# Attention values as plain fp32 products on the loaded contexts, in place of three split products

**Profile.** One profiled execution on the slowest core, in us unless ns is written; L12 is line 12 of the kernel. 1 busy time (PEld: TensorE's weight loads), 2 busy tenths in 40 slices (PEclk: granted clock), 3 DMA queues, 4 the chain that ended last, 5 costly groups with the idle time before them and its releaser, 6 DMA issues.

```text
span 709.3 us, 12340 instructions
## 1 busy us (share of the span) xinstructions
PE 691.5 (97%) x4162; PEld 607.1 (86%) x4162; DVE 451.1 (64%) x890; ACT 311.1 (44%) x508; POOL 378.0 (53%) x416
## 2 busy tenths in 40 slices
PE   7999999999999999999999999999999999999997
PEld 4779877878887789989999999999999999999996
DVE  4764456555667765677557666666666666656756
ACT  2355334654445554335444534453445344534431
POOL 5734335555555636636555465655744835755521
PEclk9999999999999999999999999999999999999999
DMA  8264037656661025202022022020120220211001
GB/s 296 91 221 120 1 102 191 161 136 196 173 181 47 1 90 210 89 1 89 16 75 89 0 90 85 4 89 23 65 89 0 89 89 0 89 53 37 1 1 52
DMA packets 41862, 60.82 MB, mean 86 GB/s; under 512 B 9864, under 2 KB 31240, under 8 KB 41440
## 3 DMA queue, kind: packets, MB, share of 16 engines
q1 hardware_dynamic: 41824, 60.33, 27.7%
HBM read 51.37 MB, written 8.94 MB: 85 GB/s over the span
## 4 chain that ended last, share of the span: by engine, by line
PE 79%; DMA 1%; ACT 1%; issue 1%; DVE 1%; POOL 1%; SPq 1%; DVEq 0%; POOLq 0%; ACTq 0%
PE bank L1626 27%; PE bank L1989 19%; PE bank L1964 17%; PE bank L1759 3%; PE bank L1801 3%; PE bank L1775 3%; PE bank L1942 2%; PE bank L1785 2%; DMA q_dram<-qhl 1%; ACT prob L833 1%; PE bank L2092 1%; PE bank L1670 0%; PE bank L1810 0%; PE bank L1913 0%; PE bank L1766 0%
## 5 line engine op out<-in xcount | busy, mean ns | idle before, releaser
L689 POOL TENSOR_TENSOR wlo<-raw,whi 128x512 fp32r<-128x512 f32 x28 | 37.9, 1354 | 149.0 <-ACT whi L986 149.0
L1008 ACT ACTIVATE hhi<-hidw 128x896 fp32r<-128x896 f32 x56 | 53.1, 949 | 117.5 <-PE bank L1989 112.9
L1626 PE MATMUL bank<-qhl,whi 128*128 128x448 f32 x352 | 100.8, 367 | 0.0
L1481 DVE TENSOR_TENSOR hlo<-hidw,hhi 128x896 fp32r<-128x896 f32 x56 | 66.9, 1194 | 44.3 <-ACT hhi L1008 44.3
L1473 DVE TENSOR_TENSOR hidw<-bank,sg 128x448 f32<-128x448 f32 x112 | 69.5, 622 | 36.8 <-PE bank L1626 36.7
L1464 DVE TENSOR_TENSOR sg<-bank,kept 128x448 f32<-128x448 f32 x112 | 69.2, 618 | 34.9 <-PE bank L1964 34.7
L1245 DVE CUSTOM_DVE_ANT_0 scored<-bank,mbias 112x375 f32<-112x375 f32 x128 | 65.1, 546 | 30.9 <-PE bank L1759 29.0
L1989 PE MATMUL bank<-hhi,wlo 128*128 128x448 f32 x224 | 82.2, 367 | 0.0
L1989 PE MATMUL bank<-hlo,whi 128*128 128x448 f32 x224 | 81.9, 366 | 0.0
L1989 PE MATMUL bank<-hhi,whi 128*128 128x448 f32 x224 | 81.9, 366 | 0.0
L1626 PEld LDWEIGHTS bank<-qhl,whi 128*128 128x128 f32 x352 | 65.5, 188 | 6.4 <-DVE hid L1374 0.4
(11 more groups left out here) (238 smaller groups left out, 1654.5 us busy)
## 6 DMA issues: line engine op xcount, KB each, us to landing
keys<-k_dram SPq DMA_DIRECT2D x48, 188.0 KB, 3.3
raw<-gate SPq DMA_DIRECT2D x16, 512.0 KB, 4.5
raw<-up SPq DMA_DIRECT2D x16, 512.0 KB, 5.4
raw<-down SPq DMA_DIRECT2D x16, 512.0 KB, 6.2
k_dram<-khl SPq DMA_DIRECT2D x16, 376.0 KB, 3.0
cwb<-cw_dram SPq DMA_DIRECT2D x1, 3584.0 KB, 11.0
qm<-q_dram SPq DMA_DIRECT2D x48, 56.0 KB, 2.5
wsq<-square SPq DMA_DIRECT2D x4, 512.0 KB, 11.5
```

Source lines behind the costliest of these rows:

```text
L689: pool.tensor_tensor(down_pair(wlo, n), down_raw(n), down_pair(whi, n).bitcast(F32), ALU.subtract).then_inc(d_lo, 1)
L1008: act.activation(hhi[:, c, :].rearrange("p (h t) -> p h t", h=2), hidw[:, 2 * c:2 * c + 2, :], ACT.Copy)\
L1481: dve.tensor_tensor(hlo[:, c, :].rearrange("p (h t) -> p h t", h=2), hidw[:, 2 * c:2 * c + 2, :], hhi[:, c, :].bitcast(F32).rearrange("p ( ...
L1626: last = mm(o, w, m, start=i == 0, stop=i == n - 1)
```

**Starting point.**

| what | before |
|---|---|
| time, median of 3 runs | 711.26 us (710.68 to 711.68) |
| time of the profiled execution | 711.11 us |
| span of the profiled execution | 709.3 us |
| PE busy | 691.5 us, 97% |
| PE weight load busy | 607.1 us, 86% |
| DVE busy | 451.1 us, 64% |
| ACT busy | 311.1 us, 44% |
| POOL busy | 378.0 us, 53% |
| PE on the chain that ended last | 79% |

**Task.**

```python
x = x + _L0_attn_ref(_layernorm(x), ...)                 # x: (8, 112, 256)
x = x + _L0_xattn_ref(_layernorm(x), ctx, ctx, mask, Wq, bq, Wk, bk, Wv, bv)   # ctx: (8, 375, 256)
x = x + _L0_ffn_ref(_layernorm(x), ...)                  # 8 experts, 256 -> 1024 -> 256

def _L0_xattn_ref(q, k, v, mask, Wq, bq, Wk, bk, Wv, bv):
    qh = _head_split(q @ Wq.T + bq)                      # 16 heads of 16
    kh = _head_split(k @ Wk.T + bk)
    vh = _head_split(v @ Wv.T + bv)
    scores = einsum('bhqd,bhkd->bhqk', qh, kh) / 4
    probs = softmax(where(mask == 0, -inf, scores))
    return einsum('bhqk,bhkd->bhqd', probs, vh)
```

**Change tried.** The value calls of batches 2 to 7 become the two plain fp32 matmuls that batches 0 and 1 already use, on `cxt` and on the loaded weight `wsq`. The split of the value weight (one operation of ACT and one of POOL) and its semaphore go. The split of the contexts stays, as the keys use it, and so do its two buffers.

```diff
-        wvhi, wvlo = (w[:, KB * D:2 * KB * D].rearrange("p (k f) -> p k f", k=KB) for w in (whi, wlo))
...
             add_value_bias(0)
-            pool.wait_ge(wv_ready, 1)
-            pool.tensor_tensor(wvlo, wsq[:, W_V, :, :], wvhi.bitcast(F32), ALU.subtract).then_inc(wv_ready, 1)
...
             value_out(1, 1, 6)
-            act.activation(wvhi, wsq[:, W_V, :, :], ACT.Copy).then_inc(wv_ready, 1)
...
                     pe.wait_ge(v_out, NK + 1)
-                if b >= 2:
-                    ts = slice(t * KT, (t + 1) * KT)
-                    pe.wait_ge(wv_ready, 2)
-                    three_passes([bank[0:KT, vbank, 0:D]],
-                                 [[(cxhi[b % 2][:, n, ts], cxlo[b % 2][:, n, ts], wvhi[:, n, :], wvlo[:, n, :])
-                                   for n in range(KB)]]).then_inc(v_done, 1)
-                    return
                 for n in range(KB):
                     ins = mm(bank[0:KT, vbank, 0:D], cxt[b % 2][:, n, t * KT:(t + 1) * KT], wsq[:, W_V, n, :],
                              start=n == 0, stop=n == KB - 1)
```

More of the change, by code:

```diff
@@ L266, in decoder_layer @@
             sem, ("st_done", "exp_done", "pv_done", "oT_out", "o_turned", "o_step", "o_read", "o_out"))
-        att_consts, wk_ready, wv_ready, ctx_high, ctx_ready = map(sem, ("att_consts", "wk_ready", "wv_ready", "ctx_high", "ctx_ready"))
+        att_consts, wk_ready, ctx_high, ctx_ready = map(sem, ("att_consts", "wk_ready", "ctx_high", "ctx_ready"))
         q_shift, q_high, p_added, passed = sem("q_shift"), sem("q_high"), sem("p_added"), sem("passed")
```

**Effect.** New time over old: 1.0029, so close to no change.

The changed kernel takes 713.35 us (median of 8 runs, 712.68 to 716.18) against 711.53 us for the kernel before beside it (8 runs, 710.68 to 713.25). The ratio is 1.0029, 95% interval 1.002 to 1.0038: slower by about 1.4 to 2.7 us. The forecast was 713.0 us in a range of 712.0 to 714.1 us.

The account below looks back on a forecast made before the run. PE was taken to bound the attention where the change acts; 1.8 us from batches 3, 5, 6 and 7 plus 0.06 us from batch 2 made about +1.9 us, forecast 713.0 us, range 712.0 to 714.1 us.

Parts of the forecast that it names:

- The cost of a call: Value calls on PE: plain takes 4 x 0.217 = 0.87 us against 0.72 us split, 0.15 us dearer each.
- The sum built on it, 1.9 us: Whole attention: 1.8 us from batches 3, 5, 6 and 7 plus 0.06 us from batch 2, about +1.9 us.
- the counter case: Attention: other engines catch up, two of four paying batches are absorbed too, giving 712.2 us; chance of within 0.2% was 0.25.
- That batch 2 and batch 4 would be nearly free: PE's waits of 0.39 us for POOL and 1.11 us for DMA absorb 0.45 us each, leaving 0.06 and nothing.
- That the other four batches would pay 0.45 us each, 1.8 us in all,: Values of batches 3, 5, 6 and 7 stand in stretches PE sets and pay in full, 4 x 0.45 = 1.8 us.
- the 0.06 us forecast for batch 2: Batch 2's values: what is left of 0.45 us after PE's 0.39 us wait for POOL's low part.
- That ACT and POOL would give nothing back: Removing the weight's split gains nothing: POOL waits 2.36 us for ACT's transposed maxima, ACT 0.72 us for PE's value rows.

**Why the prediction was right, and where a size was off.**

**The main cause.** The kernel became slower, 713.35 us against 711.53 us (+1.4 to +2.7 us), because PE bounds the attention and a value call on plain fp32 operands costs it 0.87 us where the six products of the split cost 0.72 us. The fp32r rows step by about 0.12 us at 256 columns and there are six; the plain rows step by 0.217 us and there are four. Fewer rows, more time. With only the values of batches 3, 5, 6 and 7 changed the kernel took 2.1 us more (1.3 to 3.0); with only those of batches 2 and 4 changed, 0.2 us more (-0.5 to +1.0).

The page FP8 and Floating Point Precision of the Trainium skill (TensorE Precision Notes) says that true fp32 takes four passes through the array. The trace comes near it: 0.43 us for one plain matmul against 0.12 us for one fp32r matmul of the same size is a ratio of 3.6. The split needs three such fp32r matmuls for each plain one, 0.36 us.

**The cost of a call** was forecast as 0.15 us more, from the spacing of plain rows already in the kernel. It measured 0.87 against 0.72 us in the chain, 0.15 us. The sum built on it, 1.9 us, was put on 711.1 us, the profiled execution of the kernel before, to give 713.0 us; on its median of 711.26 us, on which the counter case of 712.2 us stands, it gives 713.2 us. Both lie in the range, but the forecast did not name its base.

**That batch 2 and batch 4 would be nearly free** held. For batch 2, PE waited 0.39 us for POOL's low part of the next context, which the value calls could not delay; with them dearer the wait vanished, and the group behind it came no later. For batch 4, the queries come by a DMA that PE had set going before those calls: PE ended its part of that chain at 153.93 us, and the first of the calls starts at 160.76. Making the three value calls of batch 4 twice, 2.16 us of work, cost 1.1 us (0.4 to 1.7) and the wait of 1.1 us was gone; making those of batch 5 twice cost 2.1 us (1.4 to 2.7). The size of the DMA's wait is another matter: it was taken as 1.11 us and it lay anywhere from 0.71 to 2.32 us in the executions profiled, with the write of the queries on the chain from 5.50 to 6.90 us. The two DMA transfers on that chain account for it: in the three traces where batch 4's values are split once, the wait is their summed time less 6.71 or 6.72 us (7.62, 7.82 and 9.04 us of transfer; 0.91, 1.11 and 2.32 us of wait); in the three where they are plain, it is that time less 7.12 to 7.14 us (7.83, 8.42 and 8.80 us; 0.71, 1.28 and 1.66 us). So at any length of the DMA the dearer calls take 0.42 us out of the wait, about all that they cost PE (0.43 to 0.45 us).

**That the other four batches would pay 0.45 us each, 1.8 us in all,** was the step whose size was off. By the two traces they paid 0.36, 0.43, 0.43 and 0.34 us, 1.56 us. Behind batch 3's last value call PE waits for ACT's copy of the values, and that wait shrank from 0.32 to 0.22 us. Behind batch 7 PE waited for DVE's maxima, and that wait shrank from 0.70 to 0.52 us. These two batches paid 0.07 and 0.09 us less than the 0.43 us of the others: the first wait covers that, the second shrank by more than was saved, so other small shifts stand against it. Both waits were visible in the trace before, and were left out of the sum; the 0.06 us forecast for batch 2 came to nothing too. The attention so lost 1.5 us in the traces, against 1.9 us forecast. The difference of the medians, 1.8 us, and the middle of the ratio, 2.1 us, lie nearer to the forecast than this account does. The interval of the runs, 1.4 to 2.7 us, holds 1.5 and 1.9 alike, so the runs do not decide between them, and that the medians came so near to the forecast is in part luck.

**That ACT and POOL would give nothing back** held. With the split of the weight put back, unread, the changed kernel took 713.06 us against 711.96 us (+0.7 to +2.1 us), not more than without it, and the stretch in which it runs took 12.42 us both ways, since POOL waits 2.35 us behind it.

**The counter case,** that the other engines catch up and two of the four paying batches are absorbed too, did not happen: in the traces batches 5 and 6 paid 0.43 us each and batches 3 and 7 most of theirs. With the value calls of batch 5 made twice, 2.04 us of 2.16 were paid within that batch, and none came back later.

**What to carry to other kernels.**

Price a matmul by the distance between starts of rows of its own type, not by the number of instructions: a plain fp32 product shows as two rows and cost more here than three fp32r products. Then lay the extra time against the waits of the busy engine, batch by batch; each takes what it can hold, once, and small waits behind a call (0.1 to 0.2 us) belong in the sum as well as the large ones. To check that a wait is slack, double the work in front of it and the same work in a place without one, and compare.

**What the runs showed of the hardware.**

A long wait of PE may cost more than its length. In the two executions in which PE waited 1.66 and 2.32 us for the queries' DMA, the granted clock then fell to 0.50 of full speed within 2 us of its end, for a few us; after waits of 0.71, 0.91, 1.11 and 1.28 us at the same place it stayed at 1.00. With the 1.66 us wait the stretch behind it took 19.55 us instead of 17.03 us before, 2.5 us more than at full clock; with 2.32 us, 18.46 us, of which 0.43 us is the plain values of batch 5, so 1.0 us more. No run was made to set the length of this wait, so that it causes the fall is what six traces suggest, not shown.

The page TensorE: Matmul & The Clock Gate of the Trainium skill (Part 1: The HAM clock gate) says that the gate has two levels only, half and full rate. The traces agree: after the wait of 1.66 us, 2 us windows inside the stretch of lower clock read 0.50, those outside 1.00, and only the windows at its edges lie between (0.83, 0.97).
